# Attention scores: the left factors of two heads made in one pair of matmuls

## What was changed

`head_mat` keeps one copy of each head's 64 columns, so that two neighbouring heads together give the 128 columns of one stationary operand. A job "left" now stands for a pair of heads: two matmuls of 512 columns leave the even head on PSUM partitions 0 to 63 and the odd head on 64 to 127. ScalarE copies each half to partitions 0 to 63 of its own slot of `left` (two copies of 64 x 512), and VectorE writes the low halves to partitions 64 to 127 (two operations of 64 x 512); one semaphore increment of each engine stands behind the second of its two. `left` has four slots instead of two. There are 7 jobs "left" in a turn instead of 15, placed 2 to 5 steps ahead of the pair's first head; the job of head 0 (now pair 0) is made at step 61 of the turn before, or at the start.

```diff
--- before.py
+++ after.py
@@ -98,7 +98,7 @@
         bias_loaded, bias_scaled = sem("bias_loaded"), sem("bias_scaled")
         W = {n: sb(n, [P, 2, KT, C], F16) for n in w_names}
         w_basis = sb("w_basis", [P, 2, KT, P], F16)
-        head_mat = sb("head_mat", [P, H, P], F16)
+        head_mat = sb("head_mat", [P, H, R], F16)
         ident = sb("ident", [P, P], F32)
         big_ident = sb("big_ident", [P, P], F16)
         causal = sb("causal", [P, P], F16)
@@ -170,7 +170,7 @@
                                              scale=WSCALE).then_inc(w_high, 1)
                     nc.scalar.activation(router[:, 0], raw_router[:], ACT.Copy, scale=WSCALE).then_inc(w_high, 1)
                     act.wait_ge(head_step, 6)
-                    nc.scalar.activation(head_mat[:, :, 0:R], raw_heads[:], ACT.Copy, scale=MSCALE).then_inc(head_high, 1)
+                    nc.scalar.activation(head_mat[:], raw_heads[:], ACT.Copy, scale=MSCALE).then_inc(head_high, 1)
 
                 @block.vector
                 def _(dve):
@@ -197,10 +197,8 @@
                                                    ALU.mult, ALU.subtract).then_inc(w_low, 1)
                     dve.wait_ge(head_step, 6)
                     dve.wait_ge(head_high, 1)
-                    nc.vector.scalar_tensor_tensor(head_mat[R:P, :, 0:R], raw_heads[R:P], MSCALE,
-                                                   head_mat[R:P, :, 0:R], ALU.mult, ALU.subtract).then_inc(head_step, 1)
-                    dve.wait_ge(head_step, 7)
-                    nc.vector.tensor_copy(head_mat[:, :, R:P], head_mat[:, :, 0:R]).then_inc(head_step, 1)
+                    nc.vector.scalar_tensor_tensor(head_mat[R:P], raw_heads[R:P], MSCALE,
+                                                   head_mat[R:P], ALU.mult, ALU.subtract).then_inc(head_step, 1)
 
 
         x_res = sb("x_res", [P, TT, C], F32)
@@ -215,7 +213,7 @@
 
         latents = sb("latents", [P, 2, 2, T], F16)
         values_of = sb("values_of", [P, 2, 2, TT, H, VW], F16)
-        left = sb("left", [P, 2, T], F16)
+        left = sb("left", [P, 4, T], F16)
         neg_max = sb("neg_max", [P, STEPS], F32)
         probs = sb("probs", [P, TT, T], F32)
         probsT = sb("probsT", [P, 4, 2, T], F16)
@@ -289,10 +287,11 @@
                 for k, job in AHEAD_JOBS:
                     steps[k].append(job)
             if heads:
-                for h in range(1, H):
-
-                    k = min((TT * h - 3, TT * h - 4, TT * h - 5, TT * h - 2), key=lambda k: len(steps[k]) // 2 if k >= 0 else 9)
-                    steps[k].append(("left", h))
+                for pair in range(1, H // 2):
+
+                    at = 2 * TT * pair
+                    k = min((at - 3, at - 4, at - 5, at - 2), key=lambda k: len(steps[k]) // 2)
+                    steps[k].append(("left", pair))
             assert all(len(v) <= 3 for v in steps.values())
             return steps
 
@@ -471,7 +470,8 @@
                     elif name == "v":
                         ins = copy_high(t.next_values[:, 0, i, :, 0:HD], src[:].rearrange("p (h d) -> p h d", h=H))
                     elif name == "left":
-                        ins = copy_high(left[:, i % 2], src[:], 0.5 / 16)
+                        copy_high(left[0:R, 2 * i % 4], src[0:R], 0.5 / 16)
+                        ins = copy_high(left[0:R, 2 * i % 4 + 1], src[R:P], 0.5 / 16)
                     elif name == "x1T":
                         ins = copy_high(x1T[:, 0, i], src[:])
                     elif name == "x2T":
@@ -593,7 +593,8 @@
                         ins = low(t.next_values[:, 1, i, :, 0:HD], src[:].rearrange("p (h d) -> p h d", h=H), 1.0,
                                   t.next_values[:, 0, i, :, 0:HD])
                     elif name == "left":
-                        ins = low(left[R:P, i % 2], src[R:P], 0.5 / 16, left[R:P, i % 2])
+                        low(left[R:P, 2 * i % 4], src[0:R], 0.5 / 16, left[0:R, 2 * i % 4])
+                        ins = low(left[R:P, 2 * i % 4 + 1], src[R:P], 0.5 / 16, left[0:R, 2 * i % 4 + 1])
                     elif name == "x1T":
                         ins = low(x1T[:, 1, i], src[:], 1.0, x1T[:, 0, i])
                     elif name in ("x2T", "x3T"):
@@ -755,8 +756,9 @@
                         if i == 0:
                             pe.wait_ge(job_done, t.done(("latent", 0)))
                         of_head = t.next_latent if i == 0 else t.latent
-                        nc.tensor.matmul(out[:], head_mat[:, i, :], of_head[:, 0], start=True, stop=False)
-                        ins = nc.tensor.matmul(out[:], head_mat[:, i, :], of_head[:, 1], start=False, stop=True)
+                        pair = head_mat[:, 2 * i:2 * i + 2].rearrange("p h r -> p (h r)")
+                        nc.tensor.matmul(out[:], pair, of_head[:, 0], start=True, stop=False)
+                        ins = nc.tensor.matmul(out[:], pair, of_head[:, 1], start=False, stop=True)
                     elif name == "yT":
                         pe.wait_ge(y_normed, b * H)
                         ins = transposes(out, y, i)
@@ -823,10 +825,10 @@
                 def score_tile(t, k):
                     tile, h = k % TT, k // TT
                     n = (tile + 1) * P
-                    if tile == 0 and h > 0:
-                        pe.wait_ge(job_done, t.done(("left", h)))
+                    if tile == 0 and h > 0 and h % 2 == 0:
+                        pe.wait_ge(job_done, t.done(("left", h // 2)))
                     wait(pe, exp_done, t.g + (k - 1 if k >= 2 else 0))
-                    lhs = left[:, h % 2, tile * P:tile * P + P]
+                    lhs = left[:, h % 4, tile * P:tile * P + P]
                     out = score_bank[k % 2]
                     nc.tensor.matmul(out[:, 0:n], lhs, t.latent[:, 0, 0:n], start=True, stop=False)
                     nc.tensor.matmul(out[:, 0:n], lhs, t.latent[:, 1, 0:n], start=False, stop=False)
```

## The program it belongs to

```python
latent = jnp.einsum('btc,rc->btr', hidden_states, basis_w)
core_sym = 0.5 * (core + core.T)
centered = head_residual - head_residual.mean(axis=0, keepdims=True)
head_mats = core_sym[None] / float(H) + centered
lt = jnp.einsum('btr,hrs->bhts', latent, head_mats)
att = jnp.einsum('bhts,bus->bhtu', lt, latent) * (1.0 / math.sqrt(R))
# causal mask, softmax, times the values
```

## Where the time went without the edit

| | |
|---|---|
| median of 3 runs | 2425.03 us (2424.28 to 2426.32) |
| span of the profiled execution | 2417.2 us |
| TensorE matmul busy over the span | 2125.0 us (88%) |
| VectorE busy | 1381.6 us (57%) |
| ScalarE busy | 1012.5 us (42%) |
| GpSimd busy | 571.9 us (24%) |
| first and last matmul that reads `left` | 46.7 and 1285.3 us |

### Profiler output for the unedited kernel

The page is one execution under the profiler, slowest core; times in us unless marked ns, Lnnn a source line. Parts: engine busy times, 40 slices in busy tenths (PEclk is TensorE's granted clock), DMA queues, the critical chain, the costliest instruction groups (busy, mean ns, idle before and its releaser), DMA issues. The chain is left out here.

```text
span 2417.2 us, 48487 instructions
## 1 busy us (share of the span) xinstructions
PE 2125.0 (88%) x17162; PEld 1268.5 (52%) x17163; DVE 1381.6 (57%) x2926; ACT 1012.5 (42%) x2024; POOL 571.9 (24%) x500
## 2 busy tenths in 40 slices
PE   4789898899899798988887719999999989999997
PEld 2556566556566566566565404444444445555553
DVE  4788778788788787787785552233222133333332
ACT  3766666556565565566564222111111122222221
POOL 2421020020110200201102037665200124444443
PEclk9999999999999899999998759999999999999999
DMA  4010010200200200102002091333211145444443
GB/s 169 2 39 2 20 72 2 92 2 2 91 2 2 92 2 33 60 2 74 1 1 73 1 177 57 88 124 127 81 44 43 52 118 88 87 87 87 87 87 57
DMA packets 81510, 140.49 MB, mean 58 GB/s; under 512 B 29625, under 2 KB 29625, under 8 KB 79265
## 3 DMA queue, kind: packets, MB, share of 16 engines
q1 hardware_dynamic: 59600, 86.37, 11.5%
q0 software_dynamic: 21712, 51.46, 10.5%
HBM read 84.98 MB, written 52.83 MB: 57 GB/s over the span
## 5 line engine op out<-in xcount | busy, mean ns | idle before, releaser
L524 ACT ACTIVATE probs<-score_bank,neg_max 128x128 f32<-128x128 f32 (+3 forms) x512 | 269.9, 527 | 146.9 <-DVE neg_max L661 142.3
L461 ACT ACTIVATE probsT<-probsT_bank 128x128 f16<-128x128 f32 (+3 forms) x512 | 224.2, 438 | 153.0 <-PE probsT_bank L840 151.0
L667 DVE TENSOR_TENSOR probsT<-probsT_bank,probsT 128x128 f16<-128x128 f32 (+3 forms) x512 | 248.2, 485 | 45.3 <-ACT probsT L461 41.2
L661 DVE TENSOR_REDUCE neg_max<-score_bank 128x1 f32<-128x128 f32 (+3 forms) x512 | 243.4, 477 | 39.9 <-PE score_bank L833 35.1
L402 POOL TENSOR_SCALAR rstd<-moments 128x4 f32<-128x4 f32 x24 | 6.4, 268 | 985.9 <-DVE moments L562 985.5
L840 PE MATMUL probsT_bank<-ident,probs 128*128 128x128 f32 x1280 | 232.3, 280 | 5.8 <-ACT probs L524 5.7
L1274 PE MATMUL ffn_bank<-experts,w 128*128 128x512 f16 x512 | 195.0, 381 | 34.2 <-PEq L999 34.2
L1518 PE MATMUL ffn_bank<-experts,w 128*128 x576 | 218.9, 380 | 4.4 <-DVE w L1457 2.8
L1519 PE MATMUL ffn_bank<-experts,w 128*128 x576 | 218.9, 380 | 0.0
L1520 PE MATMUL ffn_bank<-experts,w 128*128 x576 | 218.9, 380 | 0.0
L831 PE MATMUL score_bank<-latents,left 128*128 128x128 f16 (+3 forms) x512 | 155.9, 305 | 49.9 <-ACT probs L524 33.1
(11 more groups left out here) (278 smaller groups left out, 5389.1 us busy)
## 6 DMA issues: line engine op xcount, KB each, us to landing
experts<-in_ew POOLq DMA_DIRECT2D x13, 1024.0 KB, 5.8
x_in<-in_x SPq DMA_DIRECT2D x8, 1024.0 KB, 5.6
x_res<-in_x SPq DMA_DIRECT2D x8, 1024.0 KB, 7.9
x<-x_res SPq DMA_DIRECT2D x8, 1024.0 KB, 4.3
xn<-xn SPq DMA_DIRECT2D x8, 1024.0 KB, 4.4
xn_transposed<-xT SPq DMA_DIRECT2D x8, 1024.0 KB, 4.3
experts<-xn_transposed SPq DMA_DIRECT2D x8, 1024.0 KB, 5.0
experts<-x SPq DMA_DIRECT2D x8, 1024.0 KB, 5.6
```

The lines of the kernel that those rows point to most:

```text
L461: return nc.scalar.activation(out, in_, ACT.Copy, scale=scale)
L524: nc.scalar.activation(probs[:, k % TT, 0:n], score_bank[k % 2][:, 0:n], ACT.Exp, bias=neg_max[:, k % STEPS:k % STEPS + 1], scale=1.0).the ...
L661: nc.vector.tensor_reduce(neg_max[:, k % STEPS:k % STEPS + 1], score_bank[k % 2][:, 0:n], AX_X, ALU.max, negate=True).then_inc(max_done, 1)
L667: nc.vector.tensor_tensor(probsT[:, j % 4, 1, 0:n], probsT_bank[j % 2][:, 0:n], probsT[:, j % 4, 0, 0:n], ALU.subtract).then_inc(pT_low, 1)
```

## Forecast, written ahead of the run

In the attention turns TensorE (88% busy) was taken to limit steps with long jobs, VectorE (80%) those with little. The sum was 2425 - 14 (TensorE work gained) + 3 (burst) = 2414 us, range 2401 to 2428 us.

## On the chip

Slower: a run takes 1.0% more time than it did.

| | before | after |
|---|---|---|
| median | 2424.92 us (4 runs, 2424.28 to 2426.32) | 2449.46 us (4 runs, 2447.17 to 2452.45) |
| ratio of the times | | 1.0101 (1.0089 to 1.0114) |
| span of the profiled execution | 2417.2 us | 2447.9 us |
| first to last score step of the attention turns | 46.7 to 1285.1 us | 45.7 to 1311.1 us |
| low-clock time in that stretch, from the records of the granted clock | 61 us | 116 us |

A forecast was written before the change was run, and what follows sets the result against it.

The forecast's parts named there:

- 64 pairs of matmuls go, 28 us of TensorE work: Jobs "left" in the attention turns: 16 a batch become 8 over 8 batches, at 0.44 us of TensorE each.
- An eviction of 64 partitions takes as long as one of 128: Evictions of "left": each 64-partition copy takes 0.59 us, and VectorE still has two operations of 0.69 us for two heads.
- Half of the 28 us, 14 us, is gained: Attention turns: nothing gained where VectorE is behind, but jobs "left" sit in steps with few other jobs; 14 us counted.
- VectorE set the pace: Around a job "left": VectorE is behind, the exponential waits 0.59 us for its maximum, and a shorter TensorE gains nothing.
- Two score buffers hide most of the burst; 0.05 us for each of 56 pairs, 3 us: Pairs inside turns: the next maximum is delayed up to 1.3 us, mostly hidden; 3 us added.
- The other side: VectorE stands still through the second copy, 0.59 us at 56 pairs, 2444 us: At pairs inside turns: 33 us lost, 14 us won back; chance of slower by over 0.2% was 0.16.
- the one job looked at: Profile row around a job "left": VectorE's low half starts 0.37 us after the ScalarE copy ends, the next maximum follows.

## Looking back

### Why the prediction was wrong

The main cause of the measured loss of 24.5 us: gathering the matmuls and evictions of two heads in one step costs 41.5 us, and the matmuls saved give back only 16.3 us. Both were measured apart: with the jobs gathered in pairs but TensorE's work kept at its old amount the kernel took 2465.74 us, against 2424.23 us before and 2449.46 us with the work halved.

The cost of gathering is made of waits and of a lower clock. With TensorE's long waits filled by matmuls that nobody reads, in both kernels, low-clock time in the attention turns is equal at 31 us, and the paired kernel took 2421.09 us, the single one 2409.18 us. About 11 us of the loss is thus waits less saved work, and the rest, about 13 us, goes with the larger low clock (116 against 61 us when nothing is filled). The 11 us is the difference of two runs' ratios, each with an interval of 0.1 to 0.2% to either side, so it is good to some 5 us. The lower clock comes for the most part with the gathering and not with the missing work: the mean granted clock was 0.953 with the jobs gathered and all the work kept, 0.958 with the work halved and the jobs left where they were, 0.959 before and 0.950 in the changed kernel.

- "64 pairs of matmuls go, 28 us of TensorE work." Right: the profile has 128 matmuls fewer, 27.5 us at 0.215 us.
- "An eviction of 64 partitions takes as long as one of 128." Right: 594 ns against 597 for a copy, 690 against 694 for a low half. For each head both engines have the same work as before.
- "Half of the 28 us, 14 us, is gained." Near the mark where evictions come in pairs: four matmuls a pair took 2465.74 us, two took 2449.46, 16.3 us less. Where they are spread it is far less: with one matmul for each head in place of two, and the evictions untouched, the kernel took 2419.84 us, about 4 us less than before. So the value of the removed work was 4 or 16 us by what stood around it; that VectorE set the pace where it was 4, as the prediction argues, was not tested.
- "Two score buffers hide most of the burst; 0.05 us for each of 56 pairs, 3 us." This is the step that failed, by more than ten times. Pairing with TensorE's work kept at its old amount took 2465.74 us against 2424.23, 41.5 us or 0.74 us for each of 56 pairs, its share of the clock included. The trace of a light part of the first turn shows why the buffers did not hide it: with one copy ahead of the exponential, the score matmuls two steps on already waited for 0.17 us, and the ones after for 0.71 us. A buffer whose user already waits has no slack, and with the second copy of 0.59 us the two waits became 0.90 and 1.04 us. Over all pairs the waits of score matmuls for exponentials grew from 33.1 to 56.3 us, 0.41 us a pair, eight times the 0.05 us that the sum allowed; other waits and the clock came on top.
- "The other side: VectorE stands still through the second copy, 0.59 us at 56 pairs, 2444 us." This mechanism was real, but it was priced at 33 us and letting VectorE start after the first copy gave back 14.5 us (2435.00 us). That its 2444 us came within 6 us of the measured time is in part luck: the clock, which it left out, made up for a standstill that was priced too high. It got too small a chance because the one job looked at lay in a busy stretch, where VectorE started its low half 0.37 us late and most of a standstill of 0.59 us would have been covered; in a light part of the first turn VectorE stood idle for 0.39 us ahead of its low halves in the changed kernel.
- The clock was in no term of the sum. The granted clock stood in the rows read (0.98 and 0.96), the times when it was low were not looked at. In the changed kernel all seven later turns start at a mean clock of 0.50 to 0.59; before, only the two behind a loop edge started below full clock. Low clock also follows all 14 waits of TensorE for a normalised tile, and 9 of 14 before, though these waits are as long as they were (34.8 and 35.8 us). Filling them and the idle ends of turns made the changed kernel 28 us faster without shortening a wait for exponentials (56.3 and 58.7 us). So the added short waits lowered the clock only together with the long ones that were there before.

What stays open: why low clock follows more of the same long waits once short waits are added elsewhere, which no run isolates; and why an order that puts the waits for exponentials back to 33 us (evictions split around exponential and maximum, 2435.37 us) still leaves 22 us more idle time than before. The profile shows the waits moving to other products of VectorE; no run spread the two low halves of a pair over two steps.

### What to carry to other kernels

Merging two small jobs halves the matmuls but doubles what one step asks of the engines that evict; before counting the saving, look at the consumer two steps on in the lightest part of the kernel, and if it already waits there, charge it up to the whole of the added instruction. Account for TensorE with three numbers, work removed, idle added and low clock added: a busy time that does not fall with the work is the sign of the third. Where a steady wait leaves TensorE idle just ahead of dense work, a few matmuls that nobody reads can be worth more than the saving one was after.

### What the runs showed of the hardware

- Added work made both kernels faster. 208 unread matmuls of 512 columns, 45 us of TensorE at full clock, took the changed kernel from 2449.46 to 2421.09 us and the kernel before from 2424.95 to 2409.18 us; low-clock time in the attention turns fell from 116 and 61 us to 31 us in both.
- The clock fell behind modest idle time. Outside the two loop edges (up to 7.5 us) no single idle time of TensorE in the attention turns of the changed kernel exceeded 2.6 us, and it was busy for 7.89 of the 10 us ahead of a turn that then started at a mean clock of 0.56. The length of a single idle time does not settle it: low clock followed all 14 waits of 2.4 to 2.6 us for a normalised tile in the changed kernel, and 9 of 14 waits of 2.2 to 3.1 us in the kernel before. The Trainium skill, "TensorE: Matmul & The Clock Gate", section "A second HAM failure mode: psum-queue depth-cycling", describes short idles between groups of matmuls as a cause of a changing clock; the runs agree in part: the short waits for exponentials alone did not do it, as with the longer waits filled they stood at 58.7 us and low-clock time fell from 116 to 31 us.
- An eviction of 64 partitions from one half of PSUM to the other half of SBUF costs what one of 128 partitions in place costs, on both engines (594 and 690 ns for 512 columns).
